# A fused attention and ternary FFN layer: other places for read-backs, comparisons, low parts and a load, and first products in steps

**Profile.** One profiled execution on the slowest core, in us unless ns is written; L12 is line 12 of the kernel. 1 busy time (PEld: TensorE's weight loads), 2 busy tenths in 40 slices (PEclk: granted clock), 3 DMA queues, 4 the chain that ended last, 5 costly groups with the idle time before them and its releaser, 6 DMA issues.

```text
span 1044.2 us, 15023 instructions
## 1 busy us (share of the span) xinstructions
PE 1022.6 (98%) x4774; PEld 853.5 (82%) x4774; DVE 817.0 (78%) x2217; ACT 516.5 (49%) x1234; POOL 478.1 (46%) x370
## 2 busy tenths in 40 slices
PE   8999999999999999999999999999999999999997
PEld 7887878888888888888888888778888878888885
DVE  6688767988988988988888999775476697478776
ACT  6466444655665664665644555542423442342443
POOL 5156223343343343343533554361379675657632
PEclk9999999999999999999999999999999999999999
DMA  7788666875775775766665644701021012011013
GB/s 262 252 270 241 206 186 205 222 244 182 199 220 157 204 215 162 199 204 171 177 198 154 178 134 141 197 21 41 1 72 50 1 41 65 17 36 45 11 41 121
DMA packets 95807, 149.89 MB, mean 144 GB/s; under 512 B 9200, under 2 KB 60400, under 8 KB 95728
## 3 DMA queue, kind: packets, MB, share of 16 engines
q1 hardware_dynamic: 88816, 136.35, 44.9%
q10 hardware_dynamic: 6912, 12.59, 4.0%
HBM read 94.37 MB, written 54.53 MB: 143 GB/s over the span
## 4 chain that ended last, share of the span: by engine, by line
PE 78%; DVE 7%; POOL 5%; DMA 4%; SPq 3%; issue 2%; ACT 1%; POOLq 0%; DVEq 0%; ACTq 0%
PE ps L1604 57%; PE ps L1821 10%; PE ps L1638 9%; DMA pt_lo<-aside 2%; POOL pt_lo L689 2%; SPq L549 2%; DVE probs L1307 1%; DMA vals<-v_aside 1%; POOL raw L713 1%; DVE turned L1318 1%; DVE stats L1216 1%; PE ps L1753 1%; PE ps L1660 1%; DMA probs<-in_w_v 1%; POOL work L821 1%
## 5 line engine op out<-in xcount | busy, mean ns | idle before, releaser
L689 POOL TENSOR_TENSOR pt_lo<-pt_lo,pt_hi 128x512 fp32r<-128x512 f32 (+1 forms) x128 | 200.4, 1591 | 300.7 <-ACT pt_hi L955 298.8
L1064 ACT ACTIVATE probs<-probs,negmax 128x128 f32<-128x128 f32 (+3 forms) x256 | 141.9, 557 | 92.6 <-DVE negmax L1345 92.6
L1604 PE MATMUL ps<-xt_hi,wa_hi 128*128 128x512 f32 x352 | 137.5, 391 | 0.6 <-DVE raw L1291 0.6
L1604 PE MATMUL ps<-xt_lo,wa_hi 128*128 128x512 f32 x352 | 137.7, 391 | 0.0
L1604 PE MATMUL ps<-xt_hi,wa_lo 128*128 128x512 f32 x352 | 137.5, 390 | 0.0
L1307 DVE TENSOR_SCALAR probs<-probs,rinv 128x128 f32<-128x128 f32 (+3 forms) x256 | 137.2, 558 | 0.0
L1318 DVE STREAM_TRANSPOSE turned<-probs 128x256 f32<-128x256 f32 (+1 forms) x384 | 133.5, 378 | 3.0 <-DMA aside<-turned 0.8
L955 ACT CAST pt_hi<-pt_lo 128x512 fp32r<-128x512 f32 (+1 forms) x128 | 86.8, 727 | 60.8 <-DMA pt_lo<-aside 60.8
L713 POOL TENSOR_SCALAR raw<-fraw,nthr 128x512 f32<-128x512 f32 x48 | 85.5, 1787 | 44.1 <-issue 18.3
L1340 DVE CUSTOM_DVE_ANT_0 probs<-ps,mask 128x256 f32<-128x256 f32 (+2 forms) x192 | 103.7, 551 | 2.6 <-issue 0.7
L1604 PE MATMUL ps<-wd_hi,mid_hi 128*128 128x512 f32 x256 | 99.9, 390 | 1.2 <-DVE xt_lo L1166 1.2
(11 more groups left out here) (244 smaller groups left out, 2304.9 us busy)
## 6 DMA issues: line engine op xcount, KB each, us to landing
aside<-turned SPq DMA_DIRECT2D x64, 640.0 KB, 3.6
pt_lo<-aside SPq DMA_DIRECT2D x256, 160.0 KB, 4.2
v_aside<-stage SPq DMA_DIRECT2D x16, 512.0 KB, 4.2
vals<-v_aside SPq DMA_DIRECT2D x64, 128.0 KB, 4.8
resid<-in_x_t SPq DMA_DIRECT2D x16, 256.0 KB, 5.2
raw<-in_w_q SPq DMA_DIRECT2D x16, 256.0 KB, 5.7
fraw<-in_w_up ACTq DMA_DIRECT2D x16, 256.0 KB, 4.4
raw<-in_w_dense SPq DMA_DIRECT2D x16, 256.0 KB, 4.8
```

Source lines behind the costliest of these rows:

```text
L689: nc.gpsimd.tensor_tensor(to, to.bitcast(F32), in_quarters(pt_hi[:, par, :], lo, hi).bitcast(F32), ALU.subtract).then_inc(pt_split, 1)
L1064: nc.scalar.activation(t, t, ACT.Exp, bias=negmax[:, n % 2, i:i + 1], scale=SCALE, accum_out=rowsum[:, n % 2, i:i + 1]).then_inc(exp_done, 1)
L1604: last = mm(bank_ap, w, v, start=n == 0, stop=n == len(terms) - 1)
```

**Starting point.**

| what | value |
|---|---|
| time, median of 3 runs (lowest, highest) | 1042.84 us (1042.77, 1046.13) |
| time of the profiled execution | 1046.02 us |
| its span | 1044.2 us |
| TensorE busy | 1022.6 us (98%) |
| VectorE, ScalarE, POOL busy | 817.0, 516.5, 478.1 us |

**Reference program.**

```python
q = jnp.einsum('bsh,he->bse', x, w_q).reshape(b, sq, GROUPS, HPG, KVC)
kv = jnp.einsum('bsh,he->bse', x, w_kv)
...
scores = jnp.where(causal[None, None, :, None, :], scores, -jnp.inf)
probs = jax.nn.softmax(scores, axis=-1).astype(x.dtype)
ctx = jnp.einsum('bgqpk,bkgd->bqgpd', probs, v).reshape(b, sq, HEADS * KVC)
...
x = _layernorm(x + attn(x))
up = x @ ternary(W_up).T;  gate = x @ ternary(W_gate).T
hidden = jax.nn.silu(up) * gate
x = _layernorm(x + hidden @ ternary(W_down).T)
# ternary(w) = clip(round(w / mean|w|), -1, 1) * mean|w|
```

**Change tried.** SyncE issues the read-backs of a pair of heads ahead of V's pending writes, and the last early FFN load ahead of the last read-back. POOL's comparisons go to odd slots, and one low part of pt goes between the last two. Three V tiles go to later turns. VectorE frees x1's banks earlier in pass 62 (head == G * N - 2) and takes the context's low part there later. At the start K's high and low part are made earlier among the weights' pieces, and TensorE's first K, Q and V products wait for high and low parts separately. The sums and the number of matmuls are the same.

```diff
--- before.py
+++ after.py
@@ -157,7 +157,7 @@
         aggregate_slot = 10
         norm_slots = {11: (0, 1), 12: (2, 3)}
         end_tern = {7: (0, 1), 11: (2, 3), 15: (4, 5)}
-        below_slots = {6: 0, 7: 1, 8: 2, 10: 3, 12: 4, 13: 5}
+        below_slots = {7: (0, 1), 9: (2,), 11: (3,), 13: (4, 5)}
 
 
 
@@ -165,8 +165,8 @@
 
         amid = {s: [] for s in range(G * N)}
         behind = {s: [] for s in range(G * N)}
-        for b, t, s, at in ((0, 1, 0, behind), (0, 2, 0, behind), (0, 3, 0, behind), (1, 0, 1, amid), (1, 1, 1, behind),
-                            (1, 2, 2, amid), (1, 3, 3, amid), (2, 0, 4, amid), (2, 1, 4, behind), (2, 2, 5, behind),
+        for b, t, s, at in ((0, 1, 0, behind), (0, 2, 0, behind), (0, 3, 1, amid), (1, 0, 1, behind), (1, 1, 2, amid),
+                            (1, 2, 3, amid), (1, 3, 3, behind), (2, 0, 4, amid), (2, 1, 4, behind), (2, 2, 5, behind),
                             (2, 3, 8, behind), (3, 0, 9, amid), (3, 1, 9, behind), (3, 2, 12, behind),
                             (3, 3, 13, amid)):
             at[s].append(("v", b, t))
@@ -581,15 +581,15 @@
             for g in range(G):
                 for n in range(N):
                     head = g * N + n
+                    if n % 2 == 0 and head:
+                        read_back(head - 2, head // 2 - 1, 0)
+                        read_back(head - 1, head // 2 - 1, 1)
                     for p in late[head]:
                         keep_v(p)
                     if g > G - 2:
                         for m in tern_loads.get(n, ()):
                             sp.wait_ge(tern_done, m - FRAW + 1)
                             load_ffn(m, m)
-                    if n % 2 == 0 and head:
-                        read_back(head - 2, head // 2 - 1, 0)
-                        read_back(head - 1, head // 2 - 1, 1)
                     for k, t in fetches.get(head, ()):
                         fetch_v(k, t)
                     if n % 2 == 0 and head:
@@ -600,6 +600,8 @@
                     for p in soon[head]:
                         keep_v(p)
                     if head == G * N - 1:
+                        sp.wait_ge(tern_done, 2 * ET - FRAW)
+                        load_ffn(2 * ET - 1, 2 * ET - 1)
                         read_back(head, head // 2, 1)
                     if n == 0:
                         if g < 1:
@@ -614,8 +616,6 @@
                             for m in range(FRAW):
                                 load_ffn(m, m)
 
-            sp.wait_ge(tern_done, 2 * ET - FRAW)
-            load_ffn(2 * ET - 1, 2 * ET - 1)
             for c in range(C):
                 for m in range(3 * ET):
                     at = 2 * ET + m
@@ -714,8 +714,7 @@
                                         ALU.is_lt).then_inc(below_done, 1)
 
             def below_early(n):
-                if n in below_slots:
-                    m = below_slots[n]
+                for m in below_slots.get(n, ()):
                     if m == 0:
                         pool.wait_ge(step, 4)
                     compare_below(m % 2, 0, m, m)
@@ -745,10 +744,10 @@
                         if n == aggregate_slot:
                             batch_one_over_std(0)
 
-            for m in (6, 7):
-                compare_below(m % 2, 0, m, m)
+            compare_below(0, 0, 6, 6)
+            pt_low(G * N - 2, 0)
+            compare_below(1, 0, 7, 7)
             batch_one_over_std(1)
-            pt_low(G * N - 2, 0)
             pt_low(G * N - 1, 1)
             batch_one_over_std(2)
             def t_sums(k):
@@ -887,12 +886,12 @@
 
             for piece in on_vector[:2 + KT]:
                 first_high(piece, first_hi)
-            for piece in on_pool_w[:2]:
-                first_high(piece, w_hi_done)
+            first_high(on_pool_w[0], w_hi_done)
+            act.wait_ge(k_ready, 1)
+            copy(kt[:, 0, :], ps[:, K_BANK, :]).then_inc(k_hi, 1)
+            first_high(on_pool_w[1], w_hi_done)
             for piece in on_vector[2 + KT:]:
                 first_high(piece, first_hi)
-            act.wait_ge(k_ready, 1)
-            copy(kt[:, 0, :], ps[:, K_BANK, :]).then_inc(k_hi, 1)
             act.wait_ge(q_ready, 1)
             copy(qt_hi[:], ps[:, Q_BANK, :]).then_inc(q_hi, 1)
 
@@ -1169,8 +1168,9 @@
                 hi, lo = parts(piece)
                 dve.wait_ge(first_hi, m + 1)
                 low(lo, staged(piece), hi).then_inc(first_split, 1)
-            dve.wait_ge(k_hi, 1)
-            low(kt[:, 1, :], ps[:, K_BANK, :], kt[:, 0, :]).then_inc(k_split, 1)
+                if piece == ("q", 0, 0):
+                    dve.wait_ge(k_hi, 1)
+                    low(kt[:, 1, :], ps[:, K_BANK, :], kt[:, 0, :]).then_inc(k_split, 1)
             dve.wait_ge(q_hi, 1)
             low(qt_lo[:], ps[:, Q_BANK, :], qt_hi[:]).then_inc(q_split, 1)
             dve.wait_ge(consts, 3)
@@ -1347,7 +1347,7 @@
 
                     for p in late[head]:
                         free_bank(p)
-                    if n % 2 == 0 and head > 2:
+                    if n % 2 == 0 and 2 < head < G * N - 2:
                         ctx_low(head // 2 - 2, done_b, done_h)
                     if g > G - 2:
                         gap_ffn(n)
@@ -1357,12 +1357,17 @@
                     divide(head, par, 1)
                     if n < N - 1 or g < G - 1:
                         next_q(g, n)
+                    if head == G * N - 2:
+                        ctx_low(head // 2 - 2, done_b, done_h)
                     reciprocal(head, par, 2)
                     if head:
                         dve.wait_ge(turn_sent[1 - par], 16 * ((head - 1) // 2 + 1))
                     turn(head, par, 0)
                     divide(head, par, 2)
                     turn(head, par, 1)
+                    if head == G * N - 2:
+                        for p in soon[head]:
+                            free_bank(p)
                     reciprocal(head, par, 3)
                     turn(head, par, 2)
                     divide(head, par, 3)
@@ -1371,8 +1376,9 @@
                     if g > G - 2 and n == N - 1:
                         for m in end_tern[n]:
                             first_ternary(m)
-                    for p in soon[head]:
-                        free_bank(p)
+                    if head != G * N - 2:
+                        for p in soon[head]:
+                            free_bank(p)
                     if head == G * N - 1:
                         ctx_low(G * N // 2 - 2, B - 1, 0)
                     if g > G - 2:
@@ -1691,20 +1697,42 @@
                 mm(ps[:, Q_BANK, 0:P], ones[:], ones[:], start=True, stop=True)
 
 
+
             need = {p: n + 1 for n, p in enumerate(on_vector)}
             for k in range(KT):
-
+                at = slice(k * P, (k + 1) * P)
+                pe.wait_ge(first_hi, need["x", 0, k])
+                mm(ps[:, K_BANK, :], wk_hi[:, at], xt_hi[:, k, 0:S], start=k == 0, stop=False)
+                if k == 0:
+                    pe.wait_ge(first_split, need["k", 0, 0])
+                mm(ps[:, K_BANK, :], wk_lo[:, at], xt_hi[:, k, 0:S], start=False, stop=False)
                 pe.wait_ge(first_split, need["x", 0, k])
-                at = slice(k * P, (k + 1) * P)
-                for n, (w, v) in enumerate(((wk_hi, xt_hi), (wk_hi, xt_lo), (wk_lo, xt_hi))):
-                    last = mm(ps[:, K_BANK, :], w[:, at], v[:, k, 0:S], start=k + n == 0,
-                              stop=k == KT - 1 and n == 2)
+                last = mm(ps[:, K_BANK, :], wk_hi[:, at], xt_lo[:, k, 0:S], start=False, stop=k == KT - 1)
             last.then_inc(k_ready, 1)
+            pe.wait_ge(first_hi, need["q", 0, 0])
+            for k in range(KT):
+                for v in (xt_hi, xt_lo):
+                    mm(ps[:, Q_BANK, :], wa_hi[:, 0, k * P:(k + 1) * P], v[:, k, 0:S], start=k == 0 and v is xt_hi,
+                       stop=False)
             pe.wait_ge(first_split, need["q", 0, 0])
-            q_project(0, 0)
-            pe.wait_ge(first_split, len(on_vector))
-            pe.wait_ge(wv_split, 2)
-            take_turn(("v", 0, 0))
+            for k in range(KT):
+                last = mm(ps[:, Q_BANK, :], wa_lo[:, 0, k * P:(k + 1) * P], xt_hi[:, k, 0:S], start=False,
+                          stop=k == KT - 1)
+            last.then_inc(q_ready, 1)
+            for n, k in enumerate((2, 3, 0, 1)):
+                if k < 2:
+                    pe.wait_ge(first_hi, need["v", 0, k])
+                else:
+                    pe.wait_ge(w_hi_done, k - 1)
+                mm(turn_bank(("v", 0, 0)), xt_hi[:, k, 0:P], wv_hi[:, k, :], start=n == 0, stop=False)
+                mm(turn_bank(("v", 0, 0)), xt_lo[:, k, 0:P], wv_hi[:, k, :], start=False, stop=False)
+            for n, k in enumerate((2, 3, 0, 1)):
+                if k < 2:
+                    pe.wait_ge(first_split, need["v", 0, k])
+                else:
+                    pe.wait_ge(wv_split, k - 1)
```

(2 more changed lines are left out.)

**Predicted.** TensorE was taken as the bound, busy 1022.6 of 1044.2 us. Stops at vals, start, head 0's third V tile and passage summed to 8.9 to 13.9 us; staying at the low end gave 1034 us, range 1029.5 to 1039.

**After the run.** The edit saved 1.1% of the run time.

The changed kernel takes 1032.8 us (median of 4 runs, 1032.76 to 1035.75); the kernel before took 1044.49 us beside it (4 runs, 1042.77 to 1046.92). The ratio is 0.9893 with a 95% interval of [0.9863, 0.9924], a gain of 1044.49 * 0.0107 = 11.2 us. Ratios here are not quotients of the two medians, which differ by 11.7 us. The profiled execution of the changed kernel took 1035.75 us, with a span of 1033.9 us, 10.3 us under the 1044.2 us of before.

A forecast was written before the change was run, and what follows sets the result against it.

The forecast's parts named there:

- The second stop at vals: TensorE's 2.2 us wait for vals: read-backs ahead of V's writes bring the fetch to about 139.2 us, gaining 4.0 us.
- The first stop: TensorE's earlier wait for vals: only half of the read-backs can start earlier, gaining 1 to 4 us.
- The step that treated the half-clock stretches as certain: Probs-by-V blocks behind both stops at vals: each stop costs about 2.0 + 1.8 us, with granted clocks 0.89 and 0.97.
- The start: Before the first scores: the wv_lo wait and small waits go, scores begin near 14.6 instead of 16.5 us, gaining 1.9 us.
- The passage: TensorE's waits for pt_lo (3.2 us) and xt_lo (1.2 us) shrink by 2 to 3 us together, with comparisons behind pt_lo.
- The forecast's way to no gain: DMA engines and VectorE hold early heads, clock still falls, late softmax turns gains into waits: about 1040 us; within 0.5% 0.2.

**Why the prediction was right, and which of its terms were off.**

The forecast was 1034 us (1029.5 to 1039); the kernel takes 1032.8 us. The two are 1.2 us apart partly by luck: 1034 us is 8.9 us, the low end of the forecast's sum, under the 1042.84 us that the kernel before had shown in three runs. Beside the changed kernel it took 1044.49 us, and the gain was 11.2 us. The main cause of the gain was named rightly: SyncE issues DMAs in order, and V's writes to DRAM, which wait for VectorE, stood ahead of the read-backs of probs and so of the fetch of vals. TensorE waited 1.9 and 2.2 us for vals at 100 and 151 us. With the read-backs ahead alone the kernel took 1039.45 us beside 1044.7 us, ratio 0.9945, 5.7 us faster; with all of the change but this the ratio was 0.9970 (1041.45 us), 8.0 us short of the changed kernel's 0.9893. So this part carries 5.7 to 8.0 of the 11.2 us.

The traces place it. A probs-by-V block is the 18 matmuls of probs and V for one pair of heads; there are 32, and the two stops stand ahead of the third and the fifth. How much earlier than in the kernel before a block begins is called the lead. From the second to the sixth block the lead of the changed kernel grew from 3.1 to 11.2 us and that of the kernel with the read-backs alone from 1.3 to 8.3 us; without them it stood at 3.4 and 3.7 us.

- **The second stop at vals, forecast as 4.0 us: right.** The fetch was forecast to move from 142.9 to 139.2 us, and moved to 131.4; 7.2 us of that is TensorE being earlier as a whole, and the other 4.3 us are a little more than the 3.7 forecast. From the fourth to the sixth block the lead grew from 7.2 to 11.2 us: 4.0 us. With the read-backs alone it grew by 4.0 us as well, with V's writes put back by -0.1 us.
- **The first stop, forecast as 1 to 4 us: the upper part.** From the second to the fourth block the lead grew from 3.1 to 7.2 us, 4.0 us, of which 0.7 us is a wait for pt_lo at 83 us that the forecast had counted in the passage. That wait is absent too in the kernel with the passage's part alone, whose program is the old one there, so it is no gain of the change; 3.3 us are left. With the read-backs alone it was 3.0 us. The doubt was that half of the read-backs wait for the transfer that fills aside; with the start and turns but V's writes first the fetch was issued at 89.27 us, with the read-backs first at 85.49, and the 3.8 us between were enough.
- **The step that treated the half-clock stretches as certain was wrong, though the sum was right.** The forecast added 1.8 us to each stop. In the profile of before the clock is at its lower level (1.2 GHz) for part of 98 to 105 us (mean 0.76) and of 149.5 to 157 us (mean 0.77), which costs 7 * 0.24 = 1.7 us and 7.5 * 0.23 = 1.7 us. In the eight profiles TensorE has 18 stops of 1.8 to 2.5 us behind which the clock can be read: 11 were followed by such a stretch and 7 by none. A stop of 2.1 us at 632 us in the kernel with the read-backs alone, and one of 2.3 us at 96 us in the kernel with V's writes put back, are two of the 7 (the mean clock of 630 to 640 us and of 95 to 106 us is 1.00; the rows stand at the end). The timed runs of one and the same kernel fit this: with the read-backs alone four took 1037.97 to 1038.23 us at a mean clock of 0.998 or 0.999, the other four 1040.67 to 1041.91 us at 0.997, and the kernel before spread from 1043.06 to 1049.89 us. One stretch of 1.7 us does not cover those differences; what else varies was not found. So a median holds some of the stretches and not all. The Trainium skill, "TensorE: Matmul & The Clock Gate", Part 1, says that a gate passes a part of the clock's pulses by how busy the engine has been recently, and that the number of slow matmuls at the start of one and the same kernel varies from run to run. The page says it of the start; the stops here vary in the same way, within a kernel (2.3 and 2.5 us in the kernel with V's writes put back, none behind the first, one behind the second).
- **The start, forecast as 1.9 us by itself: wrong as a separate term.** The first scores came at 15.10 us instead of 16.48, 1.4 us earlier. With the start alone the kernel was no faster (ratio 1.0017): TensorE reached head 0's third V tile sooner and waited 1.91 us for the bank, which VectorE frees behind head 0's softmax, only 0.9 us earlier than before. With V's turns alone (the third tile moved behind the next head's scores) the ratio was 0.9992. Both together brought the first block forward by 3.0 us, where the parts give -1.2 us (with a half-clock stretch of 1.7 us on the way) and +1.4 us. Start, turns and passage together, without the read-backs, had a ratio of 0.9970 (3.1 us), where each of the three alone measured nothing clear; the interval of the start alone leaves it a gain of at most 0.4 us. The forecast counted them as 1.9 and 0 to 1 us, close to the sum, and had no word on one needing the other.
- **The passage, forecast as 2 to 3 us: about right as far as can be told, hidden in the profile.** POOL's low parts of pt no longer stand behind comparisons, and TensorE's waits for them are gone: 3.2 us in all in the profile of before, 2.5 us of them in the passage. In the four other profiles with the old passage they are 1.7 to 1.8 us there, so that is what the change can be credited with; the wait for xt_lo fell from 1.2 to 0.8 us. Without this part the changed kernel took 1037.05 us, ratio 0.9922 against 0.9893, 3.0 us with overlapping intervals (4.3 us by the medians); the traces give 1.7 us. What the size is within 1.7 to 4.3 us stays open. On the old kernel alone it measured nothing clear (0.9994). In the profiled execution the lead rises from 11.2 us at the 27th block to 12.1 at the 28th, is back at 11.0 us at the 29th, behind a new wait of 1.0 us for VectorE's qt_lo at 606 us, and is 8.8 us at the 32nd, since a stop of 1.89 us at x1's first transpose stands between, with a half-clock stretch behind it. At 816 us it is 10.2 us.
- **The forecast's way to no gain named VectorE and the DMA engines, and partly came true.** VectorE is the engine behind that new stop. But the stop stood in the profile of every other kernel run here, also in those with the old passage (2.1 to 2.2 us); only the profiled execution of before lacks it. The change did not make it, and makes it 0.3 us shorter. Why that one execution of before escaped it can be read from the traces for the most part (last section): there POOL's low parts began 0.85 us behind two divides of VectorE instead of ahead of them. Why POOL was later there was not looked for.

**What to carry to other kernels.**

In a queue that issues in order, put the transfers whose inputs are ready and whose results the bottleneck waits for ahead of writes that wait for a slower engine and that nobody reads soon; look for a DMA issue that took microseconds (8.87 us for two writes, 7.8 us of it a wait for VectorE) just ahead of the one that the bottleneck's stop names. An earlier start is only worth what the next engine can follow: bring forward the first tile and, in the same change, move the tile that waits for a buffer of the slower engine. When a part alone measures nothing, test it again with the rest in place before dropping it: start and turns were 1.0017 and 0.9992 alone, and brought the first product of probs and V forward by 3.0 us together.

**What the runs showed of the hardware.**

The lower clock behind a stop of about 2 us comes behind some stops and not behind others, and costs some 1.7 us each time; runs of one kernel spread over 3 to 9 us, and this is a part of it. Windows around a stop of about 2 us (start and end, length, busy us and instructions of PE, PEld, DVE, ACT and POOL, then granted clock, DMA share and GB/s), of the kernel with the read-backs alone:

```profile
630.00:640.00 10.00, 7.93 (x41) 6.79 (x42) 8.81 (x23) 6.37 (x15) 9.02 (x6) 1.00 0.43 134
```

of the kernel with V's writes put back:

```profile
95.00:106.00 11.00, 9.54 (x48) 8.17 (x49) 8.82 (x29) 7.08 (x21) 4.86 (x4) 1.00 0.68 238
146.00:157.00 11.00, 9.61 (x42) 8.20 (x43) 8.95 (x29) 7.09 (x22) 4.52 (x4) 0.84 0.62 221
```

and of the kernel before:

```profile
98.00:105.00 7.00, 5.11 (x19) 4.20 (x19) 4.60 (x13) 5.15 (x14) 5.44 (x4) 0.76 0.87 297
149.50:157.00 7.50, 6.11 (x26) 5.28 (x27) 5.49 (x16) 5.78 (x17) 4.81 (x4) 0.77 0.58 221
```

Five stops, three with a stretch and two without. Over all eight profiles the stops with a stretch lasted 1.84 to 2.53 us and those without 1.77 to 2.34 us, so the length of a stop does not tell which it will be. A comparison of two profiles, one with and one without, can hide or feign a part of that size.

VectorE's divide of probs (L1307) is held for as long as POOL works. In the changed kernel (VectorE's and POOL's timelines, start us, us, what):

```profile
613.12 2.89 DVE L1307 TENSOR_SCALAR probs<-probs,rinv 128x128 f32<-128x128 f32 x2
```

```profile
612.75 3.10 POOL L689 TENSOR_TENSOR pt_lo<-pt_lo,pt_hi 128x512 fp32r<-128x512 f32 x2
```

The same two divides take 0.55 us in other heads, at 595.55 us for one. They end at 616.01 us, just behind POOL's low parts at 615.85 us. The Trainium skill, "SBUF — State Buffer", section "SBUF: two separate sides", says that the two engines take a shared pair of ports by an exclusive lock for a whole instruction, where VectorE runs in a two-port mode or reads two operands from SBUF. The divides' end agrees; that they run in such a mode no run here shows. The kernel before, in its one profile, at the same pair of divides:

```profile
624.12 0.53 DVE L1307 TENSOR_SCALAR probs<-probs,rinv 128x128 f32<-128x128 f32 x2
```

```profile
624.97 3.20 POOL L689 TENSOR_TENSOR pt_lo<-pt_lo,pt_hi 128x512 fp32r<-128x512 f32 x2
```

Here the divides came first, and the next two were held instead, by 1.3 us together (1.03 and 1.11 us instead of 0.37 and 0.44 us). In each of the seven other profiles POOL's low parts began 0.4 to 0.7 us ahead of the divides, these took 2.60 to 2.89 us, VectorE was busy without a gap from there until it freed x1's bank some 15 us later (15.0 of 15.1 us with the read-backs alone), and TensorE stopped for that bank for 1.89 to 2.22 us. In the kernel before VectorE lost 1.3 us instead of 2.1 us or more, and TensorE itself came 0.7 us later, behind a wait for those low parts at 628 us: 1.5 us of the stop that is missing there. So where POOL's work falls also decides how late VectorE frees TensorE's banks. That this makes the stop at resid is read from the traces; no run moved POOL's work alone to test it.
